# A triangular inverse from 32x32 blocks: four levels on four diagonal array tiles and two joins, with the projections in another order

## The chip, the cores and the metric

The program runs on one core of one Trainium2 chip, as a single launch. Its metric is the device time of that core in microseconds, the median of three runs. The core has a tensor engine (TensorE, PE in the rows, with its weight loads as PEld), a vector engine (VectorE, DVE), a scalar engine (ScalarE, ACT), a general engine (GpSimd, POOL) and a queue engine (SyncE, SP), each with an in-order queue of its own, which meet through semaphores.

## The reference, cut to what matters

A model of four layers runs on 4 sequences of 256 tokens. The change touches the attention of layer 2, a gated delta rule with 16 heads of 128. For each head, q, k and v are projections of the normalised input through a causal depthwise convolution of four taps and a SiLU; alpha and beta are sigmoids per token:

```
def step(St, inp):
    q_, k_, v_, a_, b_ = inp
    sk = jnp.einsum('bhij,bhj->bhi', St, k_)
    err = sk - v_
    Sn = a_[..., None, None] * St - b_[..., None, None] * err[..., None] * k_[..., None, :]
    o_ = jnp.einsum('bhij,bhj->bhi', Sn, q_)
    return (Sn, o_)
S0 = jnp.zeros((B, NH, D, D), dtype=x.dtype)
_, o = jax.lax.scan(step, S0, (qt, kt, vt, at, bt))
```

The output o is normalised over the head, multiplied by a sigmoid gate of the input and projected. All of it is in 32-bit floats.

## The kernel before

The stage `l2_heads_stage` handles one head per round of a loop over 16 heads, for all 4 sequences at once. The 256 tokens of a sequence are two chunks (c = 0, 1) of 128 tokens. Within a chunk the scan becomes a linear system: with M the strictly triangular matrix of decayed, beta-weighted products of the keys, the updates u are (I - M)^-1 times the right-hand side. The inverse is built in the stage, for each chunk and sequence.

Before the change the 128x128 matrix is seen as two diagonal blocks of 64 and a corner. `level(n, c, h)` works on both diagonal blocks: one product by the power in transposed form (`mt`) gives the next power and the update of the partial inverse (`mz` holds the two side by side), a second gives the next power transposed. As 64-row operands at partitions 0 and 64, the two blocks lie on two diagonal tiles of the tensor array. A level with n > 1 is 8 matmuls with 128 columns and 8 with 64 for each chunk, each of them two records in the trace. Between levels VectorE copies the power out of its bank and adds the update, and ScalarE copies `mt`. Five levels, `last_update`, `turn_inverse` (which also begins the corner) and `corner` give Y, the transposed inverse. `blocks_of_first` on VectorE prepares the first `mz`; `turn_first` and `take_first` give the first `mt`.

Between the levels TensorE's queue holds the projections of the next head p = h + 1: K, Q, V and the gate G, each in two halves (`project(p, K, "k", 0)` fills bank p0, half 1 fills p1). The two projection banks are used in the order k, q, o, v, g, where o is `turn_o(h - 1)`, the transposed output of the head before; each use waits until the one before has been read (`begin`). On ScalarE `take` empties a projection bank in two instructions, `shape_o` empties the transposed output, `exps` and `silu` work for the next head, and `take_gate` empties G. On VectorE `convolve` makes one tap of a convolution, `moments` and `normalise` the normalisation of the head before, `first` the matrix M of the next head. GpSimd makes the masked decay logs (`gaps`) for the next head and the inverse root (`invert`).

After the inverse comes a dependent chain on TensorE: `u` of chunk 0, the `state` after chunk 0, the output `o` of chunk 0, the products `ks` and `qs` of chunk 1 with the state, `u` and `o` of chunk 1; the key products `key_key` and `turn_first` of the next head lie between. The order on every engine is written out by hand in the head loop, and all banks and semaphore counts come from `l2_fill_counts`. SyncE loads the weights of head h + 2 and the decay rows of h + 1.

In the profile's lines, L2149 is `project`, L2167 and L2173 the two products of `level`, L2213 `query_key`, L2249 `turn_o`, L2255 `multiply`, L2339 and L2340 `take`, L2352 `silu`, L2368 and L2370 `exps`, L2379 `take_first`, L2390 `scaled`, L2402 `shape_o`, L2494 `convolve`, L2526 and L2531 VectorE's `level`, L2550 its `query_key`, L2556 `moments`, L2568 `normalise`, L2667 and L2670 `gaps`. L841 is a product of layer 0 with four operands of 32 output partitions each, and L2960 a transpose in the expert stage that comes before this attention.

## Time and profile before

| | us |
|---|---|
| median of the three runs | 2448.44 |
| lowest and highest run | 2447.23, 2451.44 |
| the profiled execution's own time | 2445.69 |
| its span, first to last instruction | 2443.9 |
| first level 1 of head 0 to first level 1 of head 15 | 1122.30 to 1889.67 |

All rows are from the one profiled execution, and their times count from the start of its span. A row of a timeline groups consecutive instructions of one line: start, time from the first's start to the last's end, engine, line, operation, tiles, shapes and count, and in brackets the engine's idle time ahead of it with what ended it. For a matmul, 64*64 64x128 means weights of 64 rows by 64 columns and 128 moving columns. As instructions overlap, the distance to the next group's start tells more of a group's cost than its own length does.

### The profile page before, as it was taken

What the parts mean: (1) busy time and instruction counts of PE and PEld (TensorE: products, weight loads), DVE (VectorE), ACT (ScalarE), POOL (GpSimd) and SP (SyncE); (2) the same over time, 40 slices, a digit from 0 to 9 for tenths busy, and PEclk for the clock granted to TensorE, in tenths of its full rate; (3) what the DMA queues carried; (4) which work ended last, traced back from release to release, by engine and by line L of the source; (5) the groups of instructions that cost most, each with busy time, mean ns of one, the idle gap of its engine ahead of it and who ended that gap; (6) DMA issues with size and microseconds to landing.
All of it is one profiled execution on the core that took longest, in us unless ns stands there. A gap on an engine that the chain in (4) does not pass through costs nothing. (4 is left out here: it accounts for less than half of the span.)

```text
span 2443.9 us, 40359 instructions
## 1 busy us (share of the span) xinstructions
PE 2011.6 (82%) x15277; PEld 1422.7 (58%) x15277; DVE 1321.0 (54%) x3256; ACT 865.8 (35%) x1941; POOL 469.6 (19%) x542
## 2 busy tenths in 40 slices
PE   7984779978999977558999899998999698649568
PEld 3543644556776645435776667776677575426355
DVE  6647542343663347336667776677767317442641
ACT  1012321223551223316555665566665202301110
POOL 0002410330000326602112211122111005600200
PEclk9997999997998989769999999999999898769679
DMA  4000000622202337530000000001000107650000
GB/s 151 0 14 1 1 6 13 226 92 115 93 1 92 103 111 243 173 131 27 19 19 27 29 19 19 19 19 36 19 19 2 35 26 240 204 181 2 10 5 20
DMA packets 55188, 156.61 MB, mean 64 GB/s; under 512 B 12803, under 2 KB 29785, under 8 KB 50726
## 3 DMA queue, kind: packets, MB, share of 16 engines
q1 hardware_dynamic: 43014, 126.74, 15.2%
q0 software_dynamic: 9888, 25.20, 3.1%
q10 hardware_dynamic: 2096, 2.10, 0.4%
q8 instruction: 124, 2.03, 0.3%
q14 instruction: 66, 0.54, 0.1%
HBM read 115.36 MB, written 40.48 MB: 64 GB/s over the span
## 5 line engine op out<-in xcount | busy, mean ns | idle before, releaser
L2149 PE MATMUL l_heads_ps_p<-xnT,l_heads_w 128*128 128x512 f32 x512 | 248.9, 611 | 27.7 <-ACT l_heads_taps L2340 19.5
L2494 DVE SCALAR_TENSOR_TENSOR l_heads_taps<-l_heads_padded,l_heads_conv,l_heads_taps 128x1024 f32<-128x1024 f32 x144 | 192.0, 1334 | 9.9 <-ACT l_heads_taps L2340 8.7
L2167 PE MATMUL l_heads_bank<-l_heads_mz,l_heads_mt 64*64 64x128 f32 (+1 forms) x2560 | 164.1, 269 | 1.8 <-DVE l_heads_mz L2531 1.8
L2167 PEld LDWEIGHTS l_heads_bank<-l_heads_mz,l_heads_mt 64*64 64x64 f32 x2560 | 132.4, 138 | 42.5 <-issue 38.5
L2149 PEld LDWEIGHTS l_heads_ps_p<-xnT,l_heads_w 128*128 128x128 f32 x512 | 88.1, 191 | 99.7 <-issue 62.5
L2526 DVE COPY l_heads_mz<-l_heads_bank 128x256 f32<-128x256 f32 x160 | 67.2, 420 | 116.9 <-PE l_heads_bank L2173 116.7
L2678 POOL TENSOR_SCALAR l_heads_rstd<-l_heads_mean_var 128x8 f32<-128x8 f32 x16 | 3.9, 244 | 655.0 <-DVE l_heads_mean_var L2560 655.0
L206 PE MATMUL norm_turn<-zeros,ident 128*128 128x512 f32 x120 | 66.7, 712 | 58.7 <-PEq L60 58.7
L2173 PE MATMUL l_heads_bank<-l_heads_mt,l_heads_mz 64*64 64x64 f32 x2560 | 102.7, 219 | 0.6 <-ACT l_heads_crossed L2380 0.6
L197 ACT ACT_TABLE_LOAD x10 | 12.8, 1283 | 248.2 <-PEq L60 248.2
L2385 ACT COPY l_heads_mt<-l_heads_bank 128x256 f32<-128x256 f32 x160 | 60.0, 375 | 105.8 <-PE l_heads_bank L2173 105.8
L2173 PEld LDWEIGHTS l_heads_bank<-l_heads_mt,l_heads_mz 64*64 64x64 f32 x2560 | 96.2, 136 | 0.7 <-ACT l_heads_crossed L2380 0.7
L2339 ACT COPY l_heads_padded<-l_heads_ps_p 128x512 f32<-128x512 f32 x96 | 56.2, 585 | 88.1 <-PE l_heads_ps_p L2149 88.1
L379 PE MATMUL l_ffn_a_ps_w<-l_ffn_a_term,ident 128*128 128x512 f32 x240 | 76.8, 473 | 8.9 <-DVE l_ffn_a_term L477 8.9
L578 POOL TENSOR_TENSOR l_qkv_by_sin<-l_qkv_raw,l_qkv_angle 128x512 f32<-128x512 f32 (+1 forms) x16 | 23.2, 1451 | 315.0 <-ACT l_qkv_raw L566 311.6
L206 PEld LDWEIGHTS norm_turn<-zeros,ident 128*128 128x128 f32 x120 | 26.4, 229 | 93.4 <-issue 93.4
L2505 DVE SCALAR_TENSOR_TENSOR l_heads_m_first<-l_heads_bank,l2a_table,l_heads_e 128x128 f32<-128x128 f32 x128 | 36.1, 344 | 82.5 <-PE l_heads_bank L2237 82.5
L2340 ACT ACTIVATE l_heads_taps<-l_heads_ps_p,l_heads_conv 128x512 f32<-128x512 f32 x96 | 75.9, 790 | 0.0
L1776 ACT ACTIVATE l_heads_e<-l_heads_logit,l_heads_shift 128x128 f32<-128x128 f32 (+1 forms) x128 | 56.6, 443 | 44.5 <-DVE l_heads_shift L1808 44.4
L379 PEld LDWEIGHTS l_ffn_a_ps_w<-l_ffn_a_term,ident 128*128 128x128 f32 x240 | 44.9, 194 | 46.1 <-issue 36.9
L2568 DVE TENSOR_SCALAR l_heads_on<-l_heads_o,l_heads_mean_var,l_heads_rstd 128x128 f32<-128x128 f32 x128 | 65.7, 582 | 2.1 <-POOL l_heads_rstd L2680 2.1
L1570 PE MATMUL l_project_bank<-l_project_w,l2a_oT 128*128 128x256 f32 x256 | 58.4, 393 | 7.2 <-DMA l_project_w<-in_l_wo 7.2
(676 smaller groups left out, 4788.6 us busy)
## 6 DMA issues: line engine op xcount, KB each, us to landing
l_results<-zeros SPq DMA_DIRECT2D x24, 512.0 KB, 6.1
l_ffn_a_w_in<-in_l_in_w SPq DMA_DIRECT2D x8, 1536.0 KB, 9.0
l_ffn_b_w_in<-in_l_in_w SPq DMA_DIRECT2D x8, 1536.0 KB, 10.2
l_heads_w<-in_l_w_heads SPq DMA_DIRECT2D x16, 512.0 KB, 3.4
l_heads_row<-l_rows SPq DMA_DIRECT2D x16, 512.0 KB, 3.7
l_ffn_a_w_out<-in_l_out_w SPq DMA_DIRECT2D x8, 768.0 KB, 9.3
l_ffn_a_w_in<-l_results SPq DMA_DIRECT2D x8, 768.0 KB, 7.2
l_ffn_b_w_out<-in_l_out_w SPq DMA_DIRECT2D x8, 768.0 KB, 9.3
```

Of the source, the lines that this page charges most:

```text
L206: pe.matmul(turn[:, i % KC, (i // KC) % HALVES, :], core.ident[:], core.zeros[:, 0:HALF], start=True, stop=True)
L379: mm = pe.matmul(bank[:, 0:at.stop - at.start], core.ident[:], term[n % SLOTS][:, at], start=(m == 0), stop=(m == COUNT - 1))
L1570: mm = pe.matmul(banks[t // 2][:, t % 2, :], oT[:, h, t * P:(t + 1) * P], w[:, h, :], start=(h == 0), stop=(h == heads - 1))
L1776: act.activation(e[m % 4][:, lo:hi], logit[m % 4][:, lo:hi], ACT.Exp, bias=shift[:, m % 4, j:j + 1], scale=-1.0, accum_out=total[:, n % 4, ...
L2149: mm = pe.matmul(ps_p[half][:], w[b][:, which, c, :], core.xnT[:, c, half * HALF:(half + 1) * HALF], start=(c == 0), stop=(c == KC - 1))
L2167: mm = pe.matmul(bank[c][0][half, s, 0:width * BK], mt[c][half, s, :], mz[c][half, s, 0:width].rearrange("p a n -> p (a n)"), start=True, ...
L2173: mm = pe.matmul(bank[c][1][half, s, 0:BK], mz[c][half, s, 0, :], mt[c][half, s, :], start=True, stop=True)
L2340: act.activation(taps[which][:, 2 * half:2 * half + 2, :], src, ACT.Identity, bias=conv[b][:, which, TAPS:TAPS + 1], scale=conv[b][:, whic ...
L2385: act.copy(mt[c][:], bank[c][1][:, :, 0:BK]).then_inc(read[name], 1)
L2494: dve.scalar_tensor_tensor(out=taps[which][:], in0=padded[which][:, :, j:j + SEQ], scalar=conv[p % 2][:, which, j:j + 1], in1=taps[which][ ...
L2526: last = dve.tensor_copy(mz[c][:, :, 0, :], bank[c][0][:, :, 0:BK])
L2568: last = dve.tensor_scalar(on[:, t, :], o[:, t, :], mean_var[:, t, 0:1], rstd[:, t:t + 1], ALU.subtract, ALU.mult)
```

## The change

The diagonal is taken as four blocks of 32 (B0 to B3) on four diagonal tiles of the array, with four levels in place of five. Level 1 reads `m_first` itself, with a stack of 32x32 identities (`eye`) for the first update, so `blocks_of_first` goes. `last_update` gives the transposed inverse blocks straight from TensorE (zT, two accumulated products) and the plain ones of B0 to B2. Then the blocks are joined twice: `inner_w` and `inner_x` join 32 to 64, `outer_w` and `corner` join 64 to 128. ScalarE gains `take_inverse`, `take_x` and `take_corner`, VectorE `take_w`. The projections K, Q, V and G move later in TensorE's order; on ScalarE `exps` and the SiLU of K come ahead of `shape_o`, and the SiLU of Q and the gates come at the head's end; on VectorE the normalisation is split in two. The output of chunk 1 moves from bank b10 to b12. The core of the diff:

```diff
-LEVELS2 = 6
...
-            order["b10"] += [("o", h)]
+            order["b12"] += [("o", h)]
...
-    BK = P // 2
-    TOP, LOW = slice(0, BK), slice(BK, P)
...
+    BK = P // 4
+    WIDE = P // 2
...
+                    if n == 1:
+                        for q in BLOCKS:
+                            pe.matmul(bank[c][0][q, s, 0:BK], mt[c][q, s, :], m_first[c][q, s, q], start=True, stop=True)
+                        for q in BLOCKS:
+                            mm = pe.matmul(bank[c][0][q, s, BK:2 * BK], mt[c][q, s, :], eye[q, :], start=True, stop=True)
+                    elif n < LEVELS:
+                        for q in BLOCKS:
+                            mm = pe.matmul(bank[c][0][q, s, 0:2 * BK], mt[c][q, s, :],
+                                           mz[c][q, s].rearrange("p a n -> p (a n)"), start=True, stop=True)
+                    else:
+                        for q in BLOCKS:
...
+                    for q in BLOCKS:
+                        mm = pe.matmul(bank[c][1][q, s, 0:BK], m_first[c][q, s, q] if n == 1 else mz[c][q, s, 0, :],
...
             def last_update(c, h):
...
+                pe.wait_ge(read[f"b{c}0"], nth[f"b{c}0", f"m{LEVELS}", h])
+                pe.wait_ge(read[f"b{c}1"], nth[f"b{c}1", f"mt{LEVELS}", h])
...
+                    for q in BLOCKS:
+                        pe.matmul(bank[c][1][q, s, 0:BK], mz[c][q, s, 1, :], mt[c][q, s, :], start=True, stop=False)
+                    for q in BLOCKS:
+                        mm = pe.matmul(bank[c][1][q, s, 0:BK], mz[c][q, s, 1, :], eye[q, :], start=False, stop=True)
...
+                for s in S:
+                    for q in (B0, B1, B2):
+                        mm = pe.matmul(bank[c][0][q, s, 0:BK], mt[c][q, s, :], mz[c][q, s, 1, :], start=True, stop=True)
...
+            def inner_w(c, h):
+                pe.wait_ge(inner_ready[c], h + 1)
+                begin(f"b{c}0", "w32", h)
+                for s in S:
+                    for above, below in ((B0, B1), (B2, B3)):
+                        mm = pe.matmul(bank[c][0][above, s, 0:BK], m_first[c][below, s, above], Y[c][below, s, below],
...
+            def inner_x(c, h):
+                pe.wait_ge(read[f"b{c}0"], nth[f"b{c}0", "w32", h])
+                begin(f"b{c}1", "x", h)
...
+                    for q in (B0, B2):
+                        pe.matmul(bank[c][1][q, s, 0:BK], z[c][q, s, 0:BK], w32[c][q, s, :], start=True, stop=True)
+                    mm = pe.matmul(bank[c][1][B1, s, 0:BK], w32[c][B0, s, :], z[c][B0, s, 0:BK], start=True, stop=True)
...
+            def outer_w(c, h):
+                pe.wait_ge(low_ready[c], h + 1)
+                begin(f"b{c}0", "w64", h)
...
+                    mm = pe.matmul(bank[c][0][TOP, s, 0:WIDE], m_first[c][LOW, s, TOP], Y[c][LOW, s, LOW],
...
             def corner(c, h):
...
+                pe.wait_ge(read[f"b{c}0"], nth[f"b{c}0", "w64", h])
+                begin(f"b{c}1", "corner", h)
...
+                    mm = pe.matmul(bank[c][1][TOP, s, 0:WIDE], z[c][TOP, s, :], w64[c][:, s, :], start=True, stop=True)
...
             def query_key(c, h):
...
                 query_key(0, h)
                 query_key(1, h)
-                if more:
-                    project(p, K, "k", 0)
                 level(2, 0, h)
                 level(2, 1, h)
                 if more:
-                    project(p, K, "k", 1)
+                    project(p, K, "k", 0)
                 level(3, 0, h)
                 level(3, 1, h)
+                if more:
+                    project(p, K, "k", 1)
+                level(4, 0, h)
+                level(4, 1, h)
                 turn_keys(h)
                 if more:
                     project(p, Q, "q", 0)
-                level(4, 0, h)
-                level(4, 1, h)
+                last_update(0, h)
+                last_update(1, h)
                 turn_values(0, h)
                 turn_values(1, h)
+                inner_w(0, h)
+                inner_w(1, h)
                 if more:
                     project(p, Q, "q", 1)
+                inner_x(0, h)
+                inner_x(1, h)
                 if h >= 1:
                     turn_o(h - 1)
-                level(5, 0, h)
-                level(5, 1, h)
+                outer_w(0, h)
+                outer_w(1, h)
                 if more:
                     project(p, V, "v", 0)
-                last_update(0, h)
-                last_update(1, h)
-                if more:
-                    project(p, V, "v", 1)
-                turn_inverse(0, h)
-                turn_inverse(1, h)
-                if more:
-                    project(p, G, "g", 0)
                 corner(0, h)
                 corner(1, h)
                 if more:
-                    project(p, G, "g", 1)
-                pe.wait_ge(read["b02"], nth["b02", "corner_b", h])
+                    project(p, V, "v", 1)
+                pe.wait_ge(read["b01"], nth["b01", "corner", h])
+                pe.wait_ge(read["b02"], nth["b02", "v", h])
                 multiply("b01", "u", h, lambda s: Y[0][:, s, :], lambda s: bv[0][:, s, :])
                 if more:
...
                 if more:
+                    project(p, G, "g", 0)
                     turn_first(0, p)
                 pe.wait_ge(read["b10"], nth["b10", "ks", h])
...
+                pe.wait_ge(read["b11"], nth["b11", "corner", h])
                 multiply("b11", "u", h, lambda s: Y[1][:, s, :], lambda s: r[:, s, :])
                 if more:
+                    project(p, G, "g", 1)
                     turn_first(1, p)
                 pe.wait_ge(read["b11"], nth["b11", "u", h])
...
+                multiply("b12", "o", h, lambda s: qk[1][:, s, :], lambda s: u[1][:, s, :])
             turn_o(HEADS2 - 1)
         @block.scalar
...
+                act.wait_ge(filled[name], nth[name, "zT", h])
+                if h >= 1:
+                    act.wait_ge(filled[U_BANK[c]], nth[U_BANK[c], "u", h - 1])
+                for q in (B1, B3):
+                    last = act.copy(Y[c][q, :, q], bank[c][1][q, :, 0:BK])
+                last.then_inc(inner_ready[c], 1)
+                for q in (B2, B0):
+                    last = act.copy(Y[c][q, :, q], bank[c][1][q, :, 0:BK])
+                last.then_inc(read[name], 1)
+            def take_x(c, h):
...
+                act.wait_ge(filled[name], nth[name, "x", h])
+                act.copy(Y[c][B2, :, B3], bank[c][1][B2, :, 0:BK]).then_inc(low_ready[c], 1)
+                act.copy(z[c][B1, :, 0:BK], bank[c][1][B1, :, 0:BK])
+                act.copy(Y[c][B0, :, B1], bank[c][1][B0, :, 0:BK]).then_inc(read[name], 1)
+            def take_corner(c, h):
...
+                act.wait_ge(filled[name], nth[name, "corner", h])
+                act.copy(Y[c][TOP, :, LOW], bank[c][1][TOP, :, 0:WIDE]).then_inc(read[name], 1)
             def scaled(name, what, h, dst, c, column):
...
+                take_level(2, 0, h)
+                take_level(2, 1, h)
                 if more:
                     act.wait_ge(w_loaded[p % 2], 32 * (p // 2 + 1))
                     take(p, K, "k", 0)
-                take_level(2, 0, h)
-                take_level(2, 1, h)
+                take_level(3, 0, h)
+                take_level(3, 1, h)
                 if more:
                     take(p, K, "k", 1)
-                take_level(3, 0, h)
-                take_level(3, 1, h)
+                take_level(4, 0, h)
+                take_level(4, 1, h)
                 if h >= 1:
                     silu(h, V)
-                    act.wait_ge(read["b10"], nth["b10", "o", h - 1])
+                    act.wait_ge(read["b12"], nth["b12", "o", h - 1])
                 scaled("b02", "k_end", h, k_end, 0, TO_END)
+                take_inverse(0, h)
+                take_inverse(1, h)
                 if more:
                     take(p, Q, "q", 0)
-                take_level(4, 0, h)
-                take_level(4, 1, h)
                 if h >= 1:
                     act.wait_ge(filled["b11"], nth["b11", "u", h - 1])
                 scaled("b02", "v", h, bv[0], 0, B)
                 scaled("b12", "v", h, bv[1], 1, B)
+                take_x(0, h)
+                take_x(1, h)
                 if more:
                     take(p, Q, "q", 1)
+                    exps(p, 0)
+                    exps(p, 1)
+                    silu(p, K)
                 if h >= 1:
                     shape_o(h - 1, 0)
                     shape_o(h - 1, 1)
-                take_level(5, 0, h)
-                take_level(5, 1, h)
                 if more:
-                    exps(p, 0)
-                    exps(p, 1)
+                    take(p, V, "v", 0)
+                take_corner(0, h)
+                take_corner(1, h)
                 if more:
-                    silu(p, K)
-                    take(p, V, "v", 0)
                     take(p, V, "v", 1)
-                for c in range(2):
-                    act.wait_ge(filled[f"b{c}1"], nth[f"b{c}1", "zT", h])
-                    for half in BOTH:
-                        last = act.copy(Y[c][half, :, half], bank[c][1][half, :, 0:BK])
-                    last.then_inc(read[f"b{c}1"], 1)
-                if more:
-                    silu(p, Q)
-                    take_gate(p, 0)
-                for c in range(2):
-                    act.wait_ge(filled[f"b{c}2"], nth[f"b{c}2", "corner_b", h])
-                    act.copy(Y[c][TOP, :, LOW], bank[c][2][TOP, :, 0:BK]).then_inc(read[f"b{c}2"], 1)
                 whole("b01", "u", h, u[0])
-                if more:
-                    take_gate(p, 1)
                 whole("b02", "state", h, state)
                 scaled("b12", "qs", h, o_state, 1, FROM_START)
                 if more:
                     take_first(0, p)
+                    take_gate(p, 0)
                 whole("b11", "u", h, u[1])
                 if more:
                     take_first(1, p)
+                    take_gate(p, 1)
+                    silu(p, Q)
...
+                    before = eye[:].unsqueeze(1).broadcast_to([P, SY, BK])
...
+                    before = mz[c][:, :, 1, :]
+                dve.tensor_tensor(mz[c][:, :, 1, :], bank[c][0][:, :, BK:2 * BK], before, ALU.add)\
+                    .then_inc(read[name], 1)
...
             def last_update(c, h):
...
+                dve.wait_ge(read[name], nth[name, f"m{LEVELS}", h])
+                for q, at in ((B0, 0), (B2, 0), (B1, BK)):
+                    last = dve.tensor_tensor(z[c][q, :, at:at + BK], bank[c][0][q, :, 0:BK], mz[c][q, :, 1, :], ALU.add)
+                last.then_inc(read[name], 1)
+            def take_w(what, c, h):
...
+                dve.wait_ge(filled[name], nth[name, what, h])
+                if what == "w32":
...
+                level(4, 0, h)
+                level(4, 1, h)
                 if more:
                     convolve(p, K, 0)
-                level(4, 0, h)
-                level(4, 1, h)
                 if late:
-                    normalise(h - 1)
+                    normalise(h - 1, range(TILES // 2))
+                last_update(0, h)
+                last_update(1, h)
+                if late:
+                    normalise(h - 1, range(TILES // 2, TILES))
+                take_w("w32", 0, h)
+                take_w("w32", 1, h)
                 if more:
                     convolve(p, K, 1)
-                level(5, 0, h)
-                if more:
                     convolve(p, K, 2)
-                level(5, 1, h)
+                take_w("w64", 0, h)
+                take_w("w64", 1, h)
                 if late:
                     gate_o(h - 1)
-                last_update(0, h)
-                last_update(1, h)
                 if more:
                     convolve(p, Q, 0)
-                corner(0, h)
-                corner(1, h)
-                if more:
                     convolve(p, Q, 1)
-                    convolve(p, Q, 2)
                     first(0, p)
                 dve.wait_ge(filled["b00"], nth["b00", "o", h])
                 dve.tensor_copy(tiles(o[:], 0), bank[0][0][:]).then_inc(read["b00"], 1)
-                if more:
-                    first(1, p)
                 dve.wait_ge(filled["b10"], nth["b10", "ks", h])
...
```

## Rows read from the trace of the kernel before

**Rows 1.** Windows by head: stretch, its us, busy us (instructions) by engine, granted clock, DMA.

```profile
1171.63:1889.67 718.04, 655.59 (x7899) 498.37 (x7898) 503.36 (x1120) 439.23 (x924) 131.78 (x140) 0.99 0.06 21
1480.06:1530.70 50.64, 46.17 (x567) 35.01 (x566) 35.97 (x80) 31.32 (x66) 9.41 (x10) 1.00 0.07 22
1122.30:1171.63 49.33, 46.76 (x559) 35.65 (x558) 25.94 (x54) 30.27 (x66) 4.45 (x6) 0.97 0.04 12
1889.67:1927.50 37.83, 30.97 (x509) 28.71 (x508) 20.88 (x58) 14.40 (x38) 1.92 (x2) 0.95 0.01 2
```

**Rows 2.** Waits of TensorE, heads 1 to 14: us in total, times, longest.

```profile
PE l_heads_ps_p L2249 <- DVE l_heads_on L2568: 34.8, 14, 2.5
PE l_heads_ps_p L2149 <- ACT l_heads_taps L2340: 18.2, 14, 1.3
```

**Rows 3.** Timeline of TensorE in head 6.

```profile
1429.89 2.05 PE L2213 MATMUL l_heads_bank<-l_heads_feat 128*128 128x128 f32 x16
1431.78 1.88 PE L2149 MATMUL l_heads_ps_p<-xnT,l_heads_w 128*128 128x512 f32 x4
1433.59 1.09 PE L2167 MATMUL l_heads_bank<-l_heads_mz,l_heads_mt 64*64 64x128 f32 x16
1434.51 0.63 PE L2173 MATMUL l_heads_bank<-l_heads_mt,l_heads_mz 64*64 64x64 f32 x16
1434.98 1.04 PE L2167 MATMUL l_heads_bank<-l_heads_mz,l_heads_mt 64*64 64x128 f32 x16
1435.85 0.63 PE L2173 MATMUL l_heads_bank<-l_heads_mt,l_heads_mz 64*64 64x64 f32 x16
```

**Rows 4.** Timeline of TensorE in layer 0.

```profile
254.04 0.86 PE L841 MATMUL l_heads_ps_o<-l_heads_fourth,l0a_v 128*32 128x256 f32 x16 [0.25 <-DVE l_heads_fourth L918]
```

**Rows 5.** Timeline of ScalarE, heads 5 and 6.

```profile
1401.65 1.45 ACT L2402 ACTIVATE l_heads_shaped<-l_heads_ps_p,l_heads_offset,l_heads_gain 128x512 f32<-128x512 f32 x2 [1.83 <-PE l_heads_ps_p L2249]
...
1405.31 1.28 ACT L2368 ACT_TABLE_LOAD   x1
...
1411.26 0.57 ACT L2339 COPY l_heads_padded<-l_heads_ps_p 128x512 f32<-128x512 f32 x1
...
1412.39 0.58 ACT L2339 COPY l_heads_padded<-l_heads_ps_p 128x512 f32<-128x512 f32 x1
...
1425.05 0.74 ACT L2379 COPY l_heads_mt<-l_heads_bank 64x256 f32<-64x256 f32 x2
...
1447.04 2.17 ACT L2390 ACTIVATE l_heads_bv<-l_heads_bank,l2a_table 128x128 f32<-128x128 f32 x8 [0.27 <-PE l_heads_bank L2220]
```

**Rows 6.** Timeline of VectorE in head 6.

```profile
1431.63 1.28 DVE L2550 TENSOR_TENSOR l_heads_qk<-l_heads_bank,l_heads_e 128x512 f32<-128x512 f32 x2
...
1437.27 1.28 DVE L2494 SCALAR_TENSOR_TENSOR l_heads_taps<-l_heads_padded,l_heads_conv,l_heads_taps 128x1024 f32<-128x1024 f32 x1
1438.46 1.64 DVE L2556 BATCH_NORM_STATS2 l_heads_stats<-l_heads_o 128x6 f32<-128x128 f32 x8
...
1440.69 0.39 DVE L2526 COPY l_heads_mz<-l_heads_bank 128x256 f32<-128x256 f32 x1
...
1443.18 1.77 DVE L2494 SCALAR_TENSOR_TENSOR l_heads_taps<-l_heads_padded,l_heads_conv,l_heads_taps 128x1024 f32<-128x1024 f32 x1
...
1447.14 4.39 DVE L2568 TENSOR_SCALAR l_heads_on<-l_heads_o,l_heads_mean_var,l_heads_rstd 128x128 f32<-128x128 f32 x8
```

**Rows 7.** Timeline of GpSimd in head 6.

```profile
1442.84 1.04 POOL L2667 TENSOR_TENSOR l_heads_e<-l2a_table,l_heads_row 128x512 f32<-128x512 f32 x1
...
1450.26 0.68 POOL L2670 TENSOR_SCALAR_AFFINE_SELECT l_heads_e<-l_heads_e 128x512 f32<-128x512 f32 x1
```

**Rows 8.** Windows behind two waits of TensorE, columns as above.

```profile
1451.61:1455.00 3.39, 3.39 (x22) 3.06 (x24) 1.12 (x1) 1.55 (x2) 0.00 (x0) 0.50 0.36 126
962.32:966.90 4.58, 4.57 (x22) 3.12 (x24) 2.92 (x5) 1.66 (x3) 3.67 (x4) 0.50 0.46 155
```

**Rows 9.** Timeline of TensorE in the expert stage before.

```profile
962.33 1.94 PE L2960 MATMUL l_ffn_a_bank_x<-ident,l_ffn_a_xg 128*128 128x128 f32 x8 [4.16 <-DMA l_ffn_a_xg<-l_xn_rows,l_ffn_a_take_at]
```

136 lines of the change are left out of this document (57 added, 79 removed).

## The prediction

> **What bounds the kernel now.** I read four views. The busy time by stretch comes first: heads 1 to 14 take 718.04 us, 51.29 each, and of these TensorE is busy 46.8, VectorE 36.0, ScalarE 31.4; a head at full clock takes 50.64 [rows 1]. So TensorE bounds the stage, but not alone. The waits of TensorE say where it stands: 34.8 us in 14 heads (2.5 each) at `turn_o` for VectorE's normalisation, and 18.2 us (1.3 each) at a projection for ScalarE to empty a projection bank [rows 2]. The second one matters here: ScalarE's in-order queue already reaches the path. The third view, the timeline of TensorE, gives the price of its pieces, and the timelines of the other engines those of theirs. Array time and queue order both change, so both are priced.
>
> **TensorE's pieces.** An operation of one chunk is now 8 matmuls (four sequences, two diagonal blocks) of two records each. Its 16 records take 0.47 us from their start to the next group's with 64 columns, and 0.87 with 128 [rows 3]. The two blocks run side by side, so a pair of records costs 0.058 us at 64 columns and 0.109 at 128: on that line 32 columns cost 0.032. A projection of one half takes 1.8, an eight-record 128x128 product 0.94 (1.89 for two) [rows 3].
>
> Does a row of four blocks run four abreast? This stage has no such row; the nearest is the values product of another layer, four column tiles of 32: its 16 records, eight of 256 columns and eight of 128 (the row names the first form), are busy 0.86 us in all [rows 4]. One tile after the other they would take 8 x 0.215 + 8 x 0.109 = 2.6, two abreast 1.3. So they run four abreast. I take 0.032 per four 32-wide records: 8 such rows, one "narrow" operation (16 matmuls, 32 records), are 0.27 us. The lower end is this; the upper is 0.47, the same operation if four 32-wide records cost what two 64-wide ones do.
>
> Per chunk and head before: level 1 0.94, levels 2 to 5 at 0.87 + 0.47 5.36, the last update, the turn of the inverse and the two corner products 1.7, `turn_first` 0.45: 8.45; both chunks 16.9. After: 13.5 narrow operations (one turn, three in level 1, one each in levels 2 and 3, two in level 4, three in the last update, two and a half in the 32-joins) = 3.6, and four of 0.47 (two 64-column levels, the two 64-joins, which use one tile alone) = 1.9; both chunks 11.0. TensorE is relieved of about 6 us a head. VectorE loses level 5, `blocks_of_first` and half the width of every level, some 5 us; ScalarE trades wide copies for more, smaller ones, about even. None of that is the answer: with TensorE relieved, the queues decide.
>
> **The new order, walked.** I take t = 0 at level 1 of a head.
>
> To the inverse, VectorE is last. TensorE does level 1 (6 narrow, 1.6) and the query-key products (1.9); the last lands at 3.7. From then VectorE has no gap: query-key 0.64, a convolution 1.19, level 2 of both chunks 1.0, a convolution 1.19, the moments 2.23, level 3 of chunk 0 0.5, a convolution 1.19, level 3 of chunk 1 0.5 [rows 6], so 12.15. (A narrow copy and addition together I take as 0.5; the 256-column copy is 0.39, so two are at most 0.78 and, halved, at least 0.39.) The projections K0 and K1, now one level later, end by 10.5, so TensorE stands about 1.2 us for chunk 1 of level 4. Then level 4 0.54, `turn_keys` 0.5, Q0 1.9, the transposed update 0.54, landing 0.2 and switches: 16.0.
>
> From there ScalarE is last, and it has no gap. `take_inverse` is 8 narrow copies at 0.27 (the nearest rows: 8 of 128x128 in 2.17, and 0.37 for 64x256) = 2.2; take Q0 1.13; the scaled values 2.17; `take_x` 6 copies, 1.6; take Q1 1.13; table load, four exponentials, table load and SiLU of K 5.95; the first `shape_o` 0.73 [rows 5]: 14.9. `take_x` has to wait 0.3 for VectorE, whose convolution (1.77 beside GpSimd) and two halves of the normalisation (4.39 for both, beside GpSimd's masks, which run from then for 8 us) come ahead of the 32-join's copy [rows 6, 7]. So the first `shape_o` ends at 31.2. This is the step that decides: V0 on TensorE takes bank p0 after `turn_o` did, so it waits for that `shape_o`, which stood ahead of the exponentials and now stands behind them. TensorE, through with `outer_w` at about 26 (take Q1 ends at 24.6 and lets the second half of `turn_o` in, 0.45, then `outer_w` 0.95), stands 5.2 us. In the old order the same ScalarE work lay beside level 5 and two projections and cost 1.3 us.
>
> From V0 TensorE is last again: V0 1.8, corners 1.05, V1 1.9, nine products at 0.92, G0 and G1 3.8, two turns 0.6: 17.45. The next head starts at 48.65. The wait at `turn_o` moves to bank p1 (take Q1) and lies inside ScalarE's chain; the two G projections fill the chain of `u`, `state`, `ks` and the second `u`, where 0.6 us was lost.
>
> Then the clock. In a head whose 2.5 us wait was followed by a drop, TensorE worked 3.4 us at half its clock (0.50, the 1.2 GHz level); after an idle of 4.16 us elsewhere it worked 4.58 us at half [rows 8, 9]. A wait of 5.2 us should bring the same in each head, onto V0 and the corners, which bound: half of 3.4 to 4.6 is 1.7 to 2.3, I take 1.9. A head is then 50.55 us, 0.74 less than 51.29, times 14 = 10.4 us.
>
> The first head (49.33) has no `shape_o`, no moments and no V convolution; there TensorE stands at `u` instead, behind take V0: 43.6 + 1.9, some 3.5 less. The last head (37.83) [rows 1] has no projections, exponentials or SiLU: with VectorE still at 12.15, no contended normalisation, the inverse at 14.0, `take_x` done at 20, `u` at 22 and the five dependent products and copies behind it, about 31, 6.5 less. No DMA is added or moved in the queues: the weights of head p wait for the G projection of p - 2, which now comes some 10 us later in its head and still a whole head ahead of their use. Setup (four blocks of `eye`, two more memsets) hides behind the wait for the first weights. Sum: 10.4 + 3.5 + 6.5 = 20.4 us, so 2445.69 - 20.4 = 2425.3 for an execution like the profiled one. That lay 2.75 under the median of the runs shown, 2448.44, to which the forecast belongs: **2428 us**.
>
> **The rivals.**
>
> Slower: the narrow operations are not narrow in time. Twelve of them lie on the walked path (six in level 1, two each in level 4, the transposed update and the turns), so each 0.1 us more on one costs 1.2 a head. From 0.39 (48 ns a row of four, 0.12 more) the 20.4 is gone; at 0.47 a head is 2.4 longer, 14 x 2.4 + 4 = 38, **2466 us**. Longer small copies lead to the same side: 14 lie in ScalarE's chain, at 0.37 instead of 0.27 that is 1.4 a head, 20 us, and takes the whole gain by itself. Issue could bind as well: 32 records and 32 weight loads in 0.27 us are 4 ns each, while the densest long stretch here, 64-column levels, has 14.7 (32 in 0.47) [rows 3]. That stretch is array-bound and shows no limit; were it one, a narrow operation would take 0.94 and the time go past 2530. One form of this rival is order: each matmul here is two records on one tile, and if these had to follow each other before the next tile starts, only every second record would overlap and a narrow operation would take 0.51, 2473 us. Against it stands the values product, which by that order could not be under half of 2.6 and took 0.86 [rows 4]. The Trainium skill ("TensorE: Matmul & The Clock Gate", Part 3: Packing small matmuls) states that matmuls on tiles start and end strictly in program order, with no reordering; by that rule the order form would hold and the time be the 2473, and the trace so far disagrees. I give the order form 5 of the 25 below.
>
> Much faster: TensorE is the bound all along and `shape_o` doesn't hold V0. Then a head is 46.2 - 6 + 1.2 = 41.4 and the time **2300 us**. Against it is the queue order: bank p0 is filled in the order k, q, o, v, and ScalarE reads o behind the exponentials.
>
> Faster by more: no clock is lost, because it is full again when V0 starts: 14 x 1.9 = 27 less and 4 at the ends, **2398 us**. For it speaks that eight of the 14 waits of 2.5 us brought no drop (718.04 is 14 x 50.64 and 9 us, six times 1.5); against it that this wait is twice as long.
>
> No change: the half clock lasts through V1 as well, 3.4 a head instead of 1.9: 21 us, and the gain is gone, **2449 us**.
>
> **How the numbers follow.** Forecast case 46 in 100 (2415 to 2443), slower rival 25, much faster 5, no clock loss 14, no change 10. A measurement of this kernel can tell about 0.2%, 5 us, from no change. Faster takes 43 of the forecast's 46, the 5 and the 14: 0.62. Same takes the other 3 and 9 of the no-change case: 0.12. Slower 25 and 1: 0.26. For 8 in 10 the range leaves out the much faster case and the top of the slower one, and reaches from the no-clock-loss case with shorter VectorE pieces, 2393, to the order form, 2473.
>
> **What would show it.** Right: 32x32 rows of eight groups at about 0.27 us; TensorE's largest wait, some 5 us in each of 14 heads, at the V projection with ScalarE (`shaped`) as its releaser; no wait of 2.5 us for VectorE's normalisation; a granted clock of 0.5 behind that wait; heads of about 50.5. Wrong: narrow operations at 0.4 or more, or copies of 32 rows at 0.37; a head whose largest wait is elsewhere, which would mean that I walked the queues wrongly; or V0 at full clock.

## The result, and the profile after

The changed kernel takes 2544.6 us (median of 8) against 2449.4 before: 1.039 times as long, 95% interval 1.037 to 1.041. The forecast was 2428 and the top of its range 2473. It is 4% slower, and the forecast had the wrong sign.

Windows by head again, first heads 1 to 14 together, then one head, the first head and the last (stretch, its us, busy us and instructions of TensorE, its weight loads, VectorE, ScalarE and GpSimd, then the granted clock, DMA share, GB/s):

```profile
1178.31:1976.99 798.68, 652.79 (x14954) 459.38 (x14953) 434.99 (x1036) 420.96 (x981) 144.74 (x140) 0.87 0.06 20
1464.85:1522.82 57.97, 47.13 (x1070) 33.24 (x1069) 30.67 (x74) 30.16 (x71) 10.36 (x10) 0.85 0.07 20
1125.02:1178.31 53.29, 45.28 (x1084) 33.47 (x1072) 19.46 (x45) 27.18 (x68) 4.57 (x6) 0.88 0.04 13
1976.99:2020.26 43.27, 33.74 (x957) 30.44 (x956) 19.37 (x60) 15.74 (x47) 2.93 (x2) 0.68 0.01 3
```

Beside [rows 1]: a head takes 57.05 us on average instead of 51.29, the first 4.0 more, the last 5.4 more. That is 14 x 5.76 + 4.0 + 5.4 = 90 of the 95.7 us between the two profiled executions (2541.4 and 2445.7). TensorE is busy 46.6 us a head, as before (46.8), though it has less to compute; its granted clock over these heads fell from 0.99 to 0.87; and it executes almost twice as many instructions (14954 matmul records instead of 7899).

The waits of TensorE in the same 14 heads (us in total, times, longest), those over 2.4 us:

```profile
PE l_heads_ps_p L2150 <- ACT l_heads_shaped L2462: 57.4, 14, 4.9
PE l_heads_ps_p L2283 <- ACT l_heads_taps L2376: 30.2, 14, 2.2
PE l_heads_bank L2180 <- issue: 13.1, 12, 2.4
PE l_heads_bank L2192 <- issue: 8.3, 5, 2.5
PE l_heads_bank L2196 <- issue: 7.4, 5, 2.2
PE l_heads_bank L2190 <- issue: 5.5, 4, 1.9
PE l_heads_bank L2248 <- issue: 4.6, 2, 2.8
PE l_heads_bank L2167 <- issue: 3.4, 3, 1.5
PE l_heads_bank L2241 <- issue: 3.2, 2, 1.9
PE l_heads_bank L2165 <- issue: 2.5, 2, 1.7
```

Where [rows 2] had two rows, there are now two known waits and a new kind. The first is the forecast one: V0 waits for `shape_o`, 4.1 us in each of 14 heads. The second is the one forecast to lie inside ScalarE's chain, `turn_o`'s second half for take Q1. The rest is "issue": TensorE waited for nothing that the profile can name, 52.8 us in all with the smaller rows, 3.8 a head, most of it in the middle of 32-wide products. TensorE's timeline in one head shows it (start, us, line and operation, count, and in brackets the idle time ahead):

```profile
1481.47 0.26 PE L2190 MATMUL l_heads_bank<-l_heads_mt,l_heads_mz 32*32 32x32 f32 x8
...
1483.50 0.23 PE L2192 MATMUL l_heads_bank<-l_heads_eye,l_heads_mz 32*32 32x32 f32 x3 [1.46 <-issue]
...
1487.07 0.33 PE L2196 MATMUL l_heads_bank<-l_heads_mz,l_heads_mt 32*32 32x32 f32 x7 [2.16 <-issue]
```

All these products belong to `last_update` of the two chunks, whose operands had all been copied by 1479.7, yet TensorE stood 3.6 us inside it. What the profile has beside them is the instruction queue of the DMA engines, its packets, MB and share of 16 engines in heads 1 to 14, first of before (1171.63 to 1889.67), then of after (1178.31 to 1976.99):

```profile
q8 instruction: 63, 1.03, 0.6%
```

```profile
q8 instruction: 119, 1.95, 1.0%
```

A packet is 16 KB: 4.5 a head before, 8.5 after. In the DMA records of the trace, packets start at 1481.25 and 1484.64 and land at 1482.18 and 1485.85; TensorE resumes 1.3 and 1.2 us after each landing. Of 43 gaps over 0.3 us in 14 heads that are not the two known waits, 36 end 1.2 to 1.55 us after such a packet landed; these are all that have no releaser, and the other seven have one by name. That is the theory to test: TensorE has run out of instructions.

### The profile page after: what moved, and what is told of

The parts are those of the page before. It is cut to its first block and busy times, and to the rows that moved or that the text cites. A ratio compares the mean times of both kernels' runs of the same rounds, so it can differ in the third digit from the quotient of the medians.

```text
span 2539.7 us, 56523 instructions
## 1 busy us (share of the span) xinstructions
PE 2025.1 (80%) x23341; PEld 1393.5 (55%) x23341; DVE 1240.5 (49%) x3164; ACT 845.1 (33%) x2005; POOL 484.6 (19%) x544
## 3 DMA queue, kind: packets, MB, share of 16 engines
q1 hardware_dynamic: 43014, 126.74, 14.7%
## 5 line engine op out<-in xcount | busy, mean ns | idle before, releaser
L2150 PE MATMUL l_heads_ps_p<-xnT,l_heads_w 128*128 128x512 f32 x512 | 290.4, 698 | 66.9 <-ACT l_heads_shaped L2462 57.4
L2150 PEld LDWEIGHTS l_heads_ps_p<-xnT,l_heads_w 128*128 128x128 f32 x512 | 100.9, 218 | 153.0 <-issue 79.1
L2418 ACT COPY l_heads_mt<-l_heads_bank 128x128 f32<-128x128 f32 x128 | 34.0, 266 | 121.0 <-PE l_heads_bank L2180 120.6
L1570 PEld LDWEIGHTS l_project_bank<-l_project_w,l2a_oT 128*128 128x128 f32 x256 | 49.7, 195 | 14.4 <-DMA l_project_w<-in_l_wo 7.5
L2180 PE MATMUL l_heads_bank<-l_heads_mt,l_heads_mz 32*32 32x32 f32 x3072 | 50.6, 196 | 8.2 <-issue 8.1
L2283 PE MATMUL l_heads_ps_p<-ident,l_heads_on 128*128 128x128 f32 x128 | 25.6, 338 | 36.7 <-ACT l_heads_taps L2376 30.2
L2718 POOL TENSOR_SCALAR_AFFINE_SELECT l_heads_e<-l_heads_e 128x512 f32<-128x512 f32 x64 | 53.0, 828 | 9.8 <-POOL l_heads_e L2715 0.6
L2450 ACT ACTIVATE l_heads_k_end<-l_heads_bank,l2a_table 128x128 f32<-128x128 f32 x128 | 36.5, 371 | 50.5 <-PE l_heads_bank L2289 47.9
```

What stands on the lines that cost most here:

```text
L1570: mm = pe.matmul(banks[t // 2][:, t % 2, :], oT[:, h, t * P:(t + 1) * P], w[:, h, :], start=(h == 0), stop=(h == heads - 1))
L2150: mm = pe.matmul(ps_p[half][:], w[b][:, which, c, :], core.xnT[:, c, half * HALF:(half + 1) * HALF], start=(c == 0), stop=(c == KC - 1))
L2180: mm = pe.matmul(bank[c][1][q, s, 0:BK], m_first[c][q, s, q] if n == 1 else mz[c][q, s, 0, :], mt[c][q, s, :], start=True, stop=True)
L2450: last = act.activation(dst[:, s, :], tile_of_bank[name][:, s, :], ACT.Copy, scale=columns(h, column, c)[:, s:s + 1])
L2718: pool.affine_select(out=m[:], in_=m[:], compare_op=(ALU.is_gt, ALU.is_ge)[which], fill=DONE_BEFORE, base=0, pattern=[[0, SY], [-sign, P]] ...
```

## The experiments

The two theories: 1, the supply of instructions; 2, the order of ScalarE's queue alone. All ratios below are to the kernel before the change, timed on the same chip beside the run; its median was 2451 us for the first four experiments, 2455 for the next four and 2452 for the last two. The medians hold the profiled executions and the ratios leave them out, so a ratio can be some tenths of a per cent off the quotient of two medians.

**ScalarE's order undone.**

```diff
                 if more:
                     take(p, Q, "q", 1)
+                if h >= 1:
+                    shape_o(h - 1, 0)
+                    shape_o(h - 1, 1)
+                if more:
                     exps(p, 0)
                     exps(p, 1)
                     silu(p, K)
-                if h >= 1:
-                    shape_o(h - 1, 0)
-                    shape_o(h - 1, 1)
```

> The changed kernel with one edit: ScalarE reads the two halves of turn_o (shape_o) ahead of the exponentials and SiLU of K again, as before the change. Theory 1 (instruction supply): TensorE runs out of instructions inside the dense 32-wide products; those stalls, 46 us in 13 heads of the changed kernel's trace (3.5 a head), and the half clock behind them push ScalarE's chain back. Then this edit takes only the wait at V0 away (52.5 us in 13 heads, 4.0 each), the issue stalls stay at about 3.5 a head, and ScalarE's exponentials and SiLU now hold take V0 and the corner copies behind it: in the traced head the last corner copy moves from 1508.8 to about 1506.1, so a head gains about 2.7 us, 14 x 2.7 = 38, 2507 us. Theory 2 (queue order alone): the wait of 4.0 us and the half clock on V0, the corners and V1 behind it (1.9 + 0.9 + 1.9) are the whole loss; 8.7 a head comes back, 2422 us.

Measured: 2494.6 us, ratio 1.015 (1.011 to 1.019), 50 us less than the changed kernel. The wait at V0 is gone, and the issue stalls are not; in 12 heads (1250 to 1900 us):

```profile
PE l_heads_ps_p L2283 <- ACT l_heads_taps L2376: 24.5, 12, 2.5
PE l_heads_bank L2180 <- issue: 12.0, 13, 2.3
PE l_heads_bank L2192 <- issue: 10.3, 7, 2.5
```

So order is a real part of the loss, but not theory 2's whole loss (2422), and the time is nearer to theory 1's (2507): the kernel is still slower than before, with 4.6 us of issue stalls a head.

**Half the instructions.** The pattern of the edit, at each product of `turn_first`, the levels and the last update (what this kernel computes is not the inverse):

```diff
-                        for q in BLOCKS:
-                            mm = pe.matmul(bank[c][0][q, s, 0:2 * BK], mt[c][q, s, :],
-                                           mz[c][q, s].rearrange("p a n -> p (a n)"), start=True, stop=True)
+                        for q in BOTH:
+                            mm = pe.matmul(bank[c][0][q, s, 0:2 * BK], square(c, q, s), square(c, q, s),
+                                           start=True, stop=True)
```

> The changed kernel in its own order, waits and copies, but the products of turn_first, the levels and the last update run on two 64x64 tiles instead of four 32x32 ones, with the same columns: half as many instructions for about the same array time. What they compute is no longer the inverse. Theory 1: the issue stalls (3.5 us a head) go, with the half clock behind them (Q1 took 3.24 instead of 1.8 in the traced head), so the first shape_o and V0 come some 5 us earlier in each head: 2544 - 14 x 5 = about 2474 us; the wait at V0 for shape_o stays at 4 to 5 us. Instruction packets fall from 8.5 a head to about 5. Theory 2 (order alone): no change, 2540 or more.

Measured: 2504.4 us, ratio 1.022 (1.020 to 1.024), 40 us less than the changed kernel, not 70. All waits of TensorE in 12 heads (1250 to 1900), no issue row among them:

```profile
PE l_heads_ps_p L2151 <- ACT l_heads_shaped L2467: 54.7, 12, 4.9
PE l_heads_ps_p L2288 <- ACT l_heads_taps L2381: 25.7, 12, 2.1
PE l_heads_bank L2294 <- ACT l_heads_u L2461: 0.4, 1, 0.4
```

The missing 30 us: "about the same array time" was wrong. An operation that takes 0.27 us on the 32x32 tiles took 0.47 here (`L2201` from 1301.09 to the next row's 1301.56), so a 32-column product on a 64x64 tile costs what a 64-column one does. With 0.2 us more on each of some 22 operations a head (the 32-joins keep their tiles) the kernel still became faster than the changed one: removing the stalls was worth more than the array time. That this array time is all of the missing 30 us was not tested.

**More instructions in the old kernel.** The first product of a level; the second is cut in the same way:

```diff
-                    for half in BOTH:
-                        mm = pe.matmul(bank[c][0][half, s, 0:width * BK], mt[c][half, s, :],
-                                       mz[c][half, s, 0:width].rearrange("p a n -> p (a n)"), start=True, stop=True)
+                    for part in range(2 * width):
+                        at = slice(part * BK // 2, (part + 1) * BK // 2)
+                        for half in BOTH:
+                            mm = pe.matmul(bank[c][0][half, s, at], mt[c][half, s, :],
+                                           mz[c][half, s, 0:width].rearrange("p a n -> p (a n)")[:, at],
+                                           start=True, stop=True)
```

> The kernel before, in its own order, with each product of levels 1 to 5 cut into 32-column pieces (128 columns in four, 64 in two): the same columns, the same results, 1152 more instructions a head, so about 9 packets of instructions a head instead of 4.5. Theory 1: between two levels 416 instructions have to come, at 3.4 to 3.6 us for 256 that is 5.6 to 5.8 us where the work now takes 4.5; stalls put down to issue appear in the levels and a head gets 2 to 5 us longer, 2477 to 2520 us. Rival (the array sets the price of a small product, the queue order the rest): columns and order are as before, 2449 us and no issue stalls.

Measured: 2639.1 us, ratio 1.078 (1.075 to 1.080). Both theories missed, and this run doesn't tell them apart. TensorE's timeline says why:

```profile
1310.56 1.10 PE L2178 MATMUL l_heads_bank<-l_heads_mt,l_heads_mz 64*64 64x32 f32 x32
1311.49 1.10 PE L2169 MATMUL l_heads_bank<-l_heads_mz,l_heads_mt 64*64 64x32 f32 x32
```

32 records in 0.93 us are 29 ns each, as for 64 columns [rows 3]. Halving the columns on these tiles halves nothing. A head has 576 more records, 16.7 us at 29 ns; the 128 records that were 128 columns wide (54 ns) became 25 ns cheaper, 3.2 us; 13.5 is left. The heads of the trace take 62.46 us, 11.2 more than before, as the wait at `turn_o` shrank as well (7.5 us in ten heads instead of 2.5 a head). At 29 ns a record with its weight load, 14.5 ns an instruction, TensorE's waits hold no issue row.

**The supply by itself.** Behind 16 products of 512 columns come 512 products on four 32x32 tiles, and behind 16 more 512 on two 64x64 tiles:

```diff
+            pause(16)
+            for i in range(128):
+                for q in BLOCKS:
+                    pe.matmul(bank[1][2][q, i % SY, 0:BK], core.ident[q, q], core.ident[q, q], start=True, stop=True)
+            pause(16)
+            for i in range(256):
+                for q in (TOP, LOW):
+                    pe.matmul(bank[1][2][q, i % SY, 0:WIDE], core.ident[q, q], core.ident[q, q], start=True, stop=True)
```

> The changed kernel with two streams added ahead of the first head, each behind 16 products of 512 columns: 512 products on the four 32x32 tiles (2048 instructions), then 512 products of 64 columns on two 64x64 tiles (2048 instructions). Nothing reads them. Theory 1: the 32-wide stream starts at its array speed (8.2 ns for a product's record and weight load), but after the instructions at hand are used up it runs in steps of 256 instructions every 3.4 to 3.6 us, some 25 us in all; the 64-wide stream is near the same limit by its array time (14.7 ns an instruction), 30 us, with few or no stalls. Rival (the stalls come from waits of the kernel that the profile can't name): the 32-wide stream takes 2048 x 4.1 ns = 8.4 us without a stall.

Measured, TensorE's timeline of the two streams:

```profile
1140.39 1.90 PE L2307 MATMUL l_heads_bank<-ident 32*32 32x32 f32 x202
1144.29 1.28 PE L2307 MATMUL l_heads_bank<-ident 32*32 32x32 f32 x128 [1.99 <-issue]
1147.74 1.93 PE L2307 MATMUL l_heads_bank<-ident 32*32 32x32 f32 x128 [2.18 <-issue]
1151.74 1.93 PE L2307 MATMUL l_heads_bank<-ident 32*32 32x32 f32 x128 [2.07 <-issue]
...
1167.20 0.96 PE L2307 MATMUL l_heads_bank<-ident 32*32 32x32 f32 x54 [1.52 <-issue]
...
1184.70 30.08 PE L2311 MATMUL l_heads_bank<-ident 64*64 64x64 f32 x1024
```

and the windows of the second and third group, with the granted clock third from the end:

```profile
1144.29:1145.57 1.28, 1.27 (x128) 1.16 (x128) 0.00 (x0) 0.00 (x0) 0.00 (x0) 1.00 0.05 13
1147.74:1149.67 1.93, 1.93 (x128) 1.80 (x128) 0.00 (x0) 0.00 (x0) 0.00 (x0) 0.50 0.03 8
```

Theory 1, plainly. The first 202 records (404 instructions with their weight loads) run at array speed; then come exactly 128 records, 256 instructions, one packet; the next group starts 3.45 us later, the ones behind it every 4.00 us, the granted clock having fallen to 0.50 (the 1.2 GHz level) behind stalls of 2 us, and the last one again after 3.45. The stream took 27.7 us instead of 8.4. The 64-wide stream, 14.7 ns an instruction, ran 30 us without a stall: the old kernel's densest stretch [rows 3] lies just inside the limit, which no row of it shows.

**What hides a packet.** Groups of 256 narrow instructions with 1, 2 and 3 whole-array products of 512 columns behind each:

```diff
+            for products in (1, 2, 3):
+                for group in range(8):
+                    for i in range(16):
+                        for q in BLOCKS:
+                            pe.matmul(bank[1][2][q, i % SY, 0:BK], core.ident[q, q], core.ident[q, q],
+                                      start=True, stop=True)
+                    pause(products)
+                pause(16)
```

> The changed kernel with three streams added ahead of the first head; nothing reads them. Each is 8 groups of 64 products on the 32x32 tiles (256 instructions, one packet, about 1.1 us of array time), with 1, 2 or 3 products of 512 columns on the whole array (1.04 us each) behind every group. The dense stream of the run before took a packet every 3.45 us at full clock. Theory 1 (a fixed time for each packet, hidden if other work lasts as long): with one product a cycle stays near 3.45 us and some 1.2 us of issue stall are left in it; with two (3.2 us of work) it is 3.4 to 3.5 with almost no stall; with three (4.2 us of work) 4.2 and none. Rival (the fetch starts only when the narrow products stand, so the time adds): each cycle is the work plus 2 us, 4.2, 5.2 and 6.2 us.

Measured, some rows of the stream with one product and of that with three:

```profile
1161.29 0.74 PE L2309 MATMUL l_heads_bank<-ident 32*32 32x32 f32 x64 [1.26 <-issue]
1161.96 1.12 PE L2302 MATMUL l_heads_bank<-xnT,ident 128*128 128x512 f32 x2
1163.01 0.74 PE L2309 MATMUL l_heads_bank<-ident 32*32 32x32 f32 x62
1164.74 0.76 PE L2309 MATMUL l_heads_bank<-ident 32*32 32x32 f32 x66 [0.99 <-issue]
...
1240.53 1.29 PE L2309 MATMUL l_heads_bank<-ident 32*32 32x32 f32 x128
1241.75 2.84 PE L2302 MATMUL l_heads_bank<-xnT,ident 128*128 128x512 f32 x6
1244.52 1.29 PE L2309 MATMUL l_heads_bank<-ident 32*32 32x32 f32 x128
```

With one product, 2.3 us of work, six cycles took 3.64 us each (1146.37 to 1168.19); with two, 3.1 of work, about 3.7, a little over the forecast, with stalls of 0.2 to 1.2; with three 3.99 and no stall. The time of a packet passes beside other work and doesn't add to it, so the rival is out; 3.6 to 3.7 us is what 256 instructions cost here if nothing else does.

**Fewer instructions, same result.** Level 1 in one product of 64 columns, and the last M transposed with the unit block added while it is read:

```diff
-                        for q in BLOCKS:
-                            pe.matmul(bank[c][0][q, s, 0:BK], mt[c][q, s, :], m_first[c][q, s, q], start=True, stop=True)
-                        for q in BLOCKS:
-                            mm = pe.matmul(bank[c][0][q, s, BK:2 * BK], mt[c][q, s, :], eye[q, :], start=True, stop=True)
+                        for i, q in enumerate(BLOCKS):
+                            at = 16 * c + 4 * s + i
+                            m_and_eye = first_and_eye[q, :].rearrange("p (a n) -> p a n", n=BK)[:, at:33:32 - at]
+                            mm = pe.matmul(bank[c][0][q, s, 0:2 * BK], mt[c][q, s, :], m_and_eye, start=True, stop=True)
...
-                        pe.matmul(bank[c][1][q, s, 0:BK], mz[c][q, s, 1, :], mt[c][q, s, :], start=True, stop=False)
-                    for q in BLOCKS:
-                        mm = pe.matmul(bank[c][1][q, s, 0:BK], mz[c][q, s, 1, :], eye[q, :], start=False, stop=True)
+                        mm = pe.matmul(bank[c][1][q, s, 0:BK], mz[c][q, s, 1, :], mt[c][q, s, :], start=True, stop=True)
...
+                if n == LEVELS:
+                    dve.tensor_tensor(mt[c][:], bank[c][1][:, :, 0:BK], eye[:].unsqueeze(1).broadcast_to([P, SY, BK]),
+                                      ALU.add).then_inc(read[f"b{c}1"], 1)
```

> The changed kernel with 256 fewer TensorE instructions a head (one packet of 8.5) and the same result: level 1 multiplies by the first block and the unit block in one product of 64 columns instead of two of 32, and the last M transposed is read with the unit block added (by VectorE, in place of ScalarE's copy), so the transposed inverse needs one product instead of two. The densest places, level 1 and the last update, lose a third of their instructions; array columns fall by 2 of 27 narrow operations. Theory 1 (instruction supply): most of the 3.5 us of issue stalls a head and the half clock behind them go (2.5 and 1.5 us), the wait at V0 stays at 4: 2544 - 14 x 4 = 2490 us. Theory 2 (queue order alone): two narrow operations less ahead of the inverse, 0.5 us a head, 2537 us.

> The edits of the last kernel and the ScalarE order of before (shape_o ahead of the exponentials) together, same result. That order alone gave 2495 us and left issue stalls of 4.6 us a head (55 us in 12 heads). Theory 1: of those and the half clock behind them about 5 us a head go, 2495 - 70 = 2425 us, faster than before the change. Theory 2: 2488 us.

Measured: alone 2493.0 us, ratio 1.017 (1.015 to 1.020); with ScalarE's order 2430.9 us, ratio 0.991 (0.988 to 0.994). Theory 1 had 2490 and 2425, theory 2 2537 and 2488. Each edit alone takes 2.2 to 2.4% off the changed kernel's 1.039, both together 4.8%. In heads 1 to 14 of the first the issue rows add up to 21.3 us, 1.5 a head instead of 3.8; the largest of them in the 600 us from 1250 to 1850, and the wait at V0 that stayed:

```profile
PE l_heads_ps_p L2151 <- ACT l_heads_shaped L2461: 47.8, 12, 4.9
PE l_heads_bank L2181 <- issue: 5.2, 7, 1.1
```

A packet less a head of 8.5, one eighth of the instructions, took off some 60% of the stalls. It was taken where the instructions were densest; that this is why it took so much was not tested by itself. The edit also shortens TensorE's work by two narrow operations and moves one copy per chunk, so not all of its 51 us is the supply; theory 2 gave it 7.

**Moves of order on top.** Three steps, each on the one before: TensorE's `outer_w` and ScalarE's corner copies earlier; then the corner copies and VectorE's last update earlier still; then the query-key products between the chunks of level 1.

```diff
+                outer_w(0, h)
+                outer_w(1, h)
                 if h >= 1:
                     turn_o(h - 1)
-                outer_w(0, h)
-                outer_w(1, h)
...
                     silu(p, K)
-                    take(p, V, "v", 0)
                 take_corner(0, h)
                 take_corner(1, h)
+                if more:
+                    take(p, V, "v", 0)
+                whole("b01", "u", h, u[0])
                 if more:
                     take(p, V, "v", 1)
-                whole("b01", "u", h, u[0])
```

```diff
                     exps(p, 1)
-                    silu(p, K)
                 take_corner(0, h)
                 take_corner(1, h)
                 if more:
+                    silu(p, K)
+                whole("b01", "u", h, u[0])
+                if more:
                     take(p, V, "v", 0)
-                whole("b01", "u", h, u[0])
...
-                if late:
-                    normalise(h - 1, range(TILES // 2))
                 last_update(0, h)
                 last_update(1, h)
                 if late:
-                    normalise(h - 1, range(TILES // 2, TILES))
+                    normalise(h - 1, range(TILES // 2))
                 take_w("w32", 0, h)
                 take_w("w32", 1, h)
+                if late:
+                    normalise(h - 1, range(TILES // 2, TILES))
```

```diff
                 level(1, 0, h)
-                level(1, 1, h)
                 query_key(0, h)
+                level(1, 1, h)
                 query_key(1, h)
```

> The kernel of the last line with two more moves of order: TensorE does outer_w ahead of turn_o, and ScalarE copies the corners ahead of take V0 and reads u ahead of take V1. With shape_o first, turn_o's second half stood 2.1 us for take Q1 (24.5 us in 12 heads) and V0 and the corners behind it ran at half clock (3.31 and 1.44 us instead of 1.9 and 1.0); outer_w fills 1.1 of the 2.1 us. The corner copies come 1.15 us earlier. Theory 1: 1 to 3 us a head less, 2385 to 2411 us if the last kernel is at 2425. Rival: ScalarE's exponentials and SiLU of K (5.95 us in a row) still stand between shape_o and the corners, so TensorE waits at u instead and no more than 1 us a head is gained.

> The fastest kernel so far (2416 us) with moves of order alone, same result: ScalarE copies the corners between the exponentials and SiLU of K, and reads u ahead of take V0; VectorE does the last update ahead of the normalisation of the first half and copies the 32-join ahead of that of the second half. In the trace of that kernel TensorE stood at u 27.2 us in 13 heads (2.1 each) for the corner copy behind SiLU of K, and at inner_w 11.3 us (0.9 each) for VectorE's last update behind the normalisation. Theory (these waits are on the path and nothing is queued right behind them): about 2.5 us a head less, 2416 - 35 = 2381 us. Rival (ScalarE is the bound there, so the wait goes on to the product behind, which needs SiLU of K): under 1 us a head, 2402 us or more.

> That kernel with one more move: the query-key products of each chunk (0.94 us, 32 instructions) stand between level 1 of chunk 0 and of chunk 1 and behind it, instead of both behind level 1. The same instructions a head, less densely: in the fixed time for a packet, about 3.5 us for 256 instructions, the stretch from level 1 to level 2 has the same total. Theory 1 with a buffer of one or two packets: stalls move or shrink by at most 0.5 us a head, 0 to 7 us less; what counts is the sum over a few packets, not the order inside one. Rival (only the densest 1 us counts): the stalls left in level 1 and the query-key products go, 10 us or more.

Measured: 2416.0 us, ratio 0.985 (0.982 to 0.989); 2382.0 us, 0.971 (0.969 to 0.973); 2373.9 us, 0.968 (0.966 to 0.970). The first gained 1 us a head, and its largest wait shows why no more: what was taken from `turn_o` (26.7 us before the step, 6.9 left) came back at u, as the rival said. The second took that one away and gained what was forecast. Of the third the interval overlaps with that of the second, so its step isn't settled; in its one trace the issue stalls are 1.2 us a head against 1.9, more off than the 0.5 that theory 1 allowed. Largest waits of the first of these kernels, then of the second (1250 to 1850 us, some 13 heads):

```profile
PE l_heads_bank L2288 <- ACT l_heads_y L2444: 27.2, 13, 2.4
PE l_heads_ps_p L2282 <- ACT l_heads_taps L2375: 6.9, 13, 0.5
```

```profile
PE l_heads_bank L2264 <- ACT l_heads_feat L2387: 17.6, 13, 1.4
PE l_heads_bank L2181 <- issue: 9.5, 12, 1.7
```

With fewer instructions and queues that fit, the kernel with the four 32-wide tiles thus takes 3.2% less than the kernel before. How much of this is the tiles' own isn't shown, as no run has such moves of order on the 64-wide blocks.

## Why the prediction was wrong

The step that failed is the time to the inverse, and in it the price of 13.5 narrow operations a chunk as a sum of single ones, with nothing for the supply of their instructions; ScalarE's chain behind it, which was to have no gap, failed as a consequence. One operation costs what was said, 0.27 us: the 64 records of two of them in level 1 start within 0.55 us (from 1464.85 until the next operation's first record):

```profile
1464.85 0.26 PE L2165 MATMUL l_heads_bank<-l_heads_m_first,l_heads_mt 32*32 32x32 f32 x8
...
1465.40 0.20 PE L2180 MATMUL l_heads_bank<-l_heads_mt,l_heads_m_first 32*32 32x32 f32 x1
```

Twenty-seven of them with what lies between cost more, because their instructions come at 256 in about 3.7 us, 14 ns each, and not at 4. The prediction wrote the right sum down (4 ns needed, 14.7 the densest shown, past 2530 if that were a limit) and put it aside because the stretch with 14.7 was array-bound. A stretch that is bound by something else shows no limit, but it is also the furthest that was shown; "past 2530" should have been a case with a chance of its own. That the measured 2545 lies there is partly luck: that figure took 0.94 us for every narrow operation, while here an operation with its instructions at hand ran at array speed, in 0.27, and TensorE stood when they were used up.

- **To the inverse.** The walk's mark is ScalarE's first copy of `take_inverse`, behind the transposed update of chunk 0. Forecast 16.0 us from level 1; 19.2 measured, the mean of 14 heads. Issue stalls ahead of that point are 32.8 us in 14 heads, 2.3 each. The other 0.9 was not separated: narrow products that trickle without a gap of their own, and the half clock behind stalls (in one head of the kernel with ScalarE's order undone, a stall of 2.36 us is followed by query-key products of 3.56 us instead of 2.05 [rows 3]):

```profile
1299.20 3.56 PE L2241 MATMUL l_heads_bank<-l_heads_feat 128*128 128x128 f32 x16 [2.36 <-issue]
```

- **Inverse to V0.** Forecast 15.2, measured 17.5, though the small copies took 0.26 to 0.27 us. Issue stalls behind the mark are 19.9 us in 14 heads, 1.4 each, and ScalarE has gaps: in the head shown above it stood 1.3 us at the scaled values and 3.2 at `take_x`, as the stall of 2.16 us in chunk 1's last update and a Q1 at half clock (3.24 us) held `turn_values` and `inner_x` back. So take Q1 ended 31.8 us into that head instead of 24.6, and TensorE's second half of `turn_o` and `outer_w` came later as well; V0's wait was 4.1 instead of 5.2.

```profile
1483.95 0.53 ACT L2427 COPY l_heads_y<-l_heads_bank 32x128 f32<-32x128 f32 x2 [2.38 <-PE l_heads_bank L2192]
...
1488.54 2.18 ACT L2450 ACTIVATE l_heads_bv<-l_heads_bank,l2a_table 128x128 f32<-128x128 f32 x8 [1.26 <-PE l_heads_bank L2248]
...
1493.89 0.26 ACT L2437 COPY l_heads_y<-l_heads_bank 32x128 f32<-32x128 f32 x1 [3.18 <-PE l_heads_bank L2216]
```

- **V0 to the next head.** Forecast 17.45 and 1.9 for the clock, measured 20.4. The half clock was there on V0 in all 14 heads (3.4 to 3.8 us instead of 1.98), but in 4 of them V1 was at half too, partly the "no change" rival; that and the corners are the 1.0 more. In 6 heads Q1, behind the issue stalls, was at half as well.
- **The ends.** The first head was to be 3.5 us shorter (its own figures, 49.33 less 43.6 and 1.9, give 3.8) and the last 6.5; they are 4.0 and 5.4 longer. The last has no projections between its narrow products, and its clock is the lowest of all, 0.68.
- **The rivals.** "Slower" was right in sign, and only its clause on issue came near the mechanism: neither the narrow operation (0.27) nor the small copies were dearer. Its order form (0.51 for an operation) is out with the 0.27. The Trainium skill ("TensorE: Matmul & The Clock Gate", Part 3: Packing small matmuls) states strict program order for matmuls. Level 1 disagrees with it in the form that the prediction priced.

The Trainium skill ("Runtime: NRT & Kernel Launch", Instruction fetch mechanics) states that instructions come in blocks of 256 while the current ones execute, that the cost of crossing a block is mostly hidden, and that TensorE's memory for them holds 2048. The trace agrees on the block of 256 and on the fetch running beside other work. It disagrees on the cost: this was hidden where 256 instructions lasted 3.8 to 4.0 us (the 64-wide stream, and three products between groups), and not where they could run faster. Nor were 2048 instructions at hand: a stream that followed 16.6 us of sparse work ran dry after 404.

## What to carry to other kernels

Count instructions as well as columns: each fp32 product here is four (two records and their weight loads), and a stretch that needs 256 faster than in about 3.7 us will stand once the ones at hand are used up (404 in the stream), whatever its array time. Lay long products between short ones, and where two products share a weight or a source, make one wider product of them. Where the profile puts an idle time down to "issue" in the middle of one operation, look at the instruction queue's packets before looking for a semaphore.

## What the runs showed of the hardware

- In the 32-wide stream a group that ran 1.28 us was followed by the next after 3.45, groups of 1.93 us after 4.00, but the last of these again after 3.45; the stalls between were 2.0 to 2.2 us, the last 1.5. What makes 3.45 or 4.00 of it was not separated.
- On 64x64 tiles a product of 32 columns took as long as one of 64, 29 ns a record with two tiles at work; on 32x32 tiles 32 columns took 8 to 9 ns a record with four at work, and 64 columns about 14 (32 records in 0.44 to 0.47 us).
- TensorE idle for want of instructions lost its clock like a TensorE that waits for another engine: behind stalls of 2 us the granted clock was 0.50 in the 32-wide stream.
